# State scan: GpSimd's product with B and sum into y as one instruction for two slots of the ring

### What is the reference?

```
# per sequence: u, delta are (512 channels, 512 steps); Bm, Cm are (16 states, 512 steps)
A = -exp(A_log)                                    # (channels, 16)
def step(state, xs):                               # state (channels, 16)
    d_t, B_t, C_t, u_t = xs
    dA = exp(d_t[..., None] * A)
    state = state * dA + (d_t * u_t)[..., None] * B_t[:, None, :]
    y_t = einsum('ben,bn->be', state, C_t)
    return state, y_t
...
y = y + D[None, :, None] * u
y = y * silu(z)
```

### What was edited?

GpSimd's product and sum of two neighbouring slots (two channel blocks of the same state) become one instruction of 1024 elements. The row of B is read twice by a broadcast in the free axis. GpSimd's counts (`dbu`, `ysum`) go by pairs; ScalarE and VectorE still work slot by slot. The products run two pairs ahead instead of three slots, and the pieces in GpSimd's order are halved, with its part of the tail from pair 27 (slot 54) on.

```diff
-AHEAD = 3
+WIDE = 2
+WIDES = SLOTS // WIDE
+RING_WIDES = RING // WIDE
+AHEAD = 2
-SCAN_TAIL = 53
+SCAN_TAIL = {"pool": 27, "act": 53, "pe": 53, "dve": 53}
...
-    "pool": pieces(("scan", 53, 9), ("ln_q", 0, 1), ("gate_z", 0, 1), ("scan", 62, 2), ("scan_end", 0, 1), ("soft", 0, 1),
-        ("gate_z", 1, 1), ("smooth1", 0, 1), ("weights", 0, 1), ("scan_go", 0, 1), ("ln_x", 0, 1), ("scan", 0, 6), ("smooth2", 0, 1),
-        ("scan", 6, 11), ("ln_f", 0, 1), ("scan", 17, 36)),
+    "pool": pieces(("scan", 27, 4), ("ln_q", 0, 1), ("gate_z", 0, 1), ("scan", 31, 1), ("scan_end", 0, 1), ("soft", 0, 1),
+        ("gate_z", 1, 1), ("smooth1", 0, 1), ("weights", 0, 1), ("scan_go", 0, 1), ("ln_x", 0, 1), ("scan", 0, 3), ("smooth2", 0, 1),
+        ("scan", 3, 5), ("ln_f", 0, 1), ("scan", 8, 19)),
...
-            def dbu(b, i):
-                n, e = divmod(i, T)
+            def dbu(b, g):
+                n, e = divmod(g * WIDE, T)
+                at = g % RING_WIDES * WIDE
                 if n == 0:
-                    after(pool, "du_g", b, e + 1)
+                    after(pool, "du_g", b, e + WIDE)
                 after(pool, "evB", b, n + 1)
-                after(pool, "ysum", b, i - RING + 1)
-                if i == RING - 2:
+                after(pool, "ysum", b, g - RING_WIDES + 1)
+                if g == RING_WIDES - 1:
                     after(pool, "smooth1_p", b, 2)
-                nc.gpsimd.tensor_tensor(ring[:, i % RING, :], du[:, e, :], Bs[:, n % 2, :], ALU.mult).then_inc(sems["dbu"], 1)
+                nc.gpsimd.tensor_tensor(ring[:, at:at + WIDE, :], du[:, e:e + WIDE, :],
+                                        Bs[:, n % 2, :].unsqueeze(1).broadcast_to([P, WIDE, L]), ALU.mult).then_inc(sems["dbu"], 1)
...
-            def add_up(b, i):
-
-                n, e = divmod(i, T)
-                after(pool, "cmul", b, i + 1)
-                if i == 0:
+            def add_up(b, g):
+
+                e = g * WIDE % T
+                at = g % RING_WIDES * WIDE
+                after(pool, "cmul", b, (g + 1) * WIDE)
+                if g == 0:
                     after(pool, "y_init", b, T)
-                if n:
-                    after(pool, "ysum", b, i - T + 1)
-                nc.gpsimd.tensor_tensor(y[:, e, :], y[:, e, :], ring[:, i % RING, :], ALU.add).then_inc(sems["ysum"], 1)
-
-            def scan(b, when, i):
-                if i + AHEAD < SLOTS:
-                    dbu(b, i + AHEAD)
-                if i:
-                    add_up(b, i - 1)
+                if g * WIDE >= T:
+                    after(pool, "ysum", b, g - T // WIDE + 1)
+                nc.gpsimd.tensor_tensor(y[:, e:e + WIDE, :], y[:, e:e + WIDE, :], ring[:, at:at + WIDE, :], ALU.add).then_inc(sems["ysum"], 1)
+
+            def scan(b, when, g):
+                if g + AHEAD < WIDES:
+                    dbu(b, g + AHEAD)
+                if g:
+                    add_up(b, g - 1)
...
             def evac_b(b, n):
...
-                after(act, "dbu", b, (n - 1) * T)
+                after(act, "dbu", b, (n - 1) * T // WIDE)
...
             def scan(b, when, i):
                 after(dve, "exp", b, i + 1)
-                after(dve, "dbu", b, i + 1)
+                after(dve, "dbu", b, i // WIDE + 1)
```

More of the change, by code:

```diff
@@ L106, with is_late @@
 ONCE = {"weights", "load_w"}
-def is_late(stage, k):
-    return stage in LATE or (stage == "scan" and k >= SCAN_TAIL)
+def is_late(name, stage, k):
+    return stage in LATE or (stage == "scan" and k >= SCAN_TAIL[name])
 TAKES = {"ctx_t": [CK], "in_proj": [1] * T, "x_proj": [1], "y_add": [T], "dt_proj": [T], "cmax1": [1, 1], "xt_x": [T], "smooth1": [2], "hid": [1] * DK,
@@ L154 @@
        "x_proj_p": 1, "x_proj_a": 1, "x_proj_v": 6, "dt_proj_p": T, "dt_proj_a": 2 * T + 3, "soft_v": 1, "soft_g": 2 * T,
-       "evB": NS, "castB": NS, "castC": NS, "exp": SLOTS, "scan": SLOTS, "cmul": SLOTS, "dbu": SLOTS, "ysum": SLOTS,
+       "evB": NS, "castB": NS, "castC": NS, "exp": SLOTS, "scan": SLOTS, "cmul": SLOTS, "dbu": WIDES, "ysum": WIDES,
        "y_gate_v": 2, "y_add_p": T, "y_add_v": T, "y_init": T,
@@ L316, in walk @@
             for s, k in ORDER[name]:
-                if not is_late(s, k):
+                if not is_late(name, s, k):
                     stages[s](0, FIRST, k)
@@ L322, in walk @@
                         continue
-                    stages[s](b - 1 if is_late(s, k) else b, LOOP, k)
+                    stages[s](b - 1 if is_late(name, s, k) else b, LOOP, k)
             for s, k in ORDER[name]:
-                if is_late(s, k):
+                if is_late(name, s, k):
                     stages[s](B - 1, LAST, k)
@@ L442, in scan_go @@
                     dbu(b, i)
-            def add_up(b, i):
-                n, e = divmod(i, T)
-                after(pool, "cmul", b, i + 1)
-                if i == 0:
-                    after(pool, "y_init", b, T)
-                if n:
-                    after(pool, "ysum", b, i - T + 1)
-                nc.gpsimd.tensor_tensor(y[:, e, :], y[:, e, :], ring[:, i % RING, :], ALU.add).then_inc(sems["ysum"], 1)
-            def scan(b, when, i):
-                if i + AHEAD < SLOTS:
-                    dbu(b, i + AHEAD)
-                if i:
-                    add_up(b, i - 1)
+            def add_up(b, g):
[3 more added lines that the diff above has]
+                if g == 0:
+                    after(pool, "y_init", b, T)
+                if g * WIDE >= T:
[6 more added lines that the diff above has]
+                    add_up(b, g - 1)
             def scan_end(b, when, piece):
-                add_up(b, SLOTS - 1)
+                add_up(b, WIDES - 1)
             def weights(b, when, piece):
@@ L1099, in y_gate @@
                 after(dve, "gate_z_a", b, hi)
-                after(dve, "ysum", b, SLOTS)
+                after(dve, "ysum", b, WIDES)
                 nc.vector.tensor_tensor(y[:, lo:hi, :], y[:, lo:hi, :], hb[:, lo:hi, :], ALU.mult).then_inc(sems["y_gate_v"], 1)
```

### What does the profiler show before the change?

One profiled execution on the slowest core, in us unless ns is written; L12 is line 12 of the kernel. 1 busy time (PEld: TensorE's weight loads), 2 busy tenths in 40 slices (PEclk: granted clock), 3 DMA queues, 4 the chain that ended last, 5 costly groups with the idle time before them and its releaser, 6 DMA issues.

```text
span 1263.9 us, 13340 instructions
## 1 busy us (share of the span) xinstructions
PE 906.3 (72%) x3956; PEld 502.4 (40%) x3956; DVE 937.1 (74%) x1148; ACT 644.4 (51%) x922; POOL 779.0 (62%) x625
## 2 busy tenths in 40 slices
PE   4423247797948488987858588988857588889588
PEld 2212126363325235554334235554234335555243
DVE  4789998869387988678387998678487998687311
ACT  2566346645726345836726345837626345847120
POOL 0158789976162779987171779987171779997000
PEclk9656558898788578988887678989887678999779
DMA  7303000000000002210100001310000000300000
GB/s 214 133 1 133 0 17 1 4 30 1 34 0 1 1 1 92 92 37 1 34 0 1 1 1 62 122 37 1 7 27 1 1 1 35 133 1 1 1 0 34
DMA packets 25806, 40.80 MB, mean 32 GB/s; under 512 B 7076, under 2 KB 9672, under 8 KB 25208
## 3 DMA queue, kind: packets, MB, share of 16 engines
q1 hardware_dynamic: 25720, 39.80, 9.0%
HBM read 35.60 MB, written 4.19 MB: 31 GB/s over the span
## 4 chain that ended last, share of the span: by engine, by line
PE 30%; DVE 21%; issue 19%; POOL 14%; ACT 12%; SPq 2%; DMA 1%; POOLq 0%; DVEq 0%; ACTq 0%
PE main L922 8%; PE main L740 8%; DVE ring L1143 6%; POOL ring L427 5%; POOL y L452 4%; PE main L975 3%; PE main L688 3%; DVE ring L1137 2%; PE main L756 2%; ACT fq L672 2%; POOL ring L434 1%; PE main L763 1%; PE main L770 1%; ACT L672 1%; ACT L573 1%
## 5 line engine op out<-in xcount | busy, mean ns | idle before, releaser
L452 POOL TENSOR_TENSOR y<-y,ring 128x512 f32<-128x512 f32 x256 | 340.9, 1333 | 165.2 <-ACT y L561 87.9
L1143 DVE TENSOR_TENSOR_SCAN ring<-dA,ring 128x512 f32<-128x512 f32 x256 | 310.9, 1216 | 60.5 <-ACT dA L573 55.9
L427 POOL TENSOR_TENSOR ring<-du,Bs 128x512 f32<-128x512 f32 x256 | 344.5, 1348 | 1.0 <-ACT Bs L568 1.0
L573 ACT ACTIVATE dA<-delta,A_c 128x512 f32<-128x512 f32 x256 | 174.1, 689 | 199.8 <-DVE ring L1143 198.9
L922 PE MATMUL main<-late,fq 128*128 128x512 f32 x512 | 234.1, 616 | 0.7 <-ACT fq L672 0.7
L1137 DVE TENSOR_TENSOR ring<-ring,bcC 128x512 f32<-128x512 f32 x256 | 169.1, 662 | 41.6 <-PE bcC L790 41.6
L740 PE MATMUL main<-hb,w_hl 128*128 128x256 f16 x1536 | 182.8, 280 | 18.4 <-ACT fq L672 9.3
L740 PEld LDWEIGHTS main<-hb,w_hl 128*128 128x128 f16 x1536 | 152.9, 101 | 51.0 <-ACT fq L672 12.4
L922 PEld LDWEIGHTS main<-late,fq 128*128 128x128 f32 x512 | 100.4, 198 | 126.8 <-issue 124.7
L434 POOL TENSOR_TENSOR ring<-ring,du 128x512 f32<-128x512 f32 x16 | 23.3, 1456 | 121.0 <-ACT ring L552 121.0
L790 PE MATMUL bcC<-bc,pick 96*128 96x512 bf16 x64 | 28.4, 444 | 63.4 <-DVE ring L1137 63.4
(11 more groups left out here) (230 smaller groups left out, 1330.3 us busy)
## 6 DMA issues: line engine op xcount, KB each, us to landing
late<-in_L_ffn_w_dram SPq DMA_DIRECT2D x5, 4096.0 KB, 15.1
xc<-in_x_dram SPq DMA_DIRECT2D x4, 1024.0 KB, 5.1
fq<-in_fside_BxS2xS_dram SPq DMA_DIRECT2D x4, 1024.0 KB, 5.3
out_dram<-x SPq DMA_DIRECT2D x4, 1024.0 KB, 11.7
c_sb<-in_ctx_dram SPq DMA_DIRECT2D x4, 512.0 KB, 9.9
late<-in_L_ffn_V_dram SPq DMA_DIRECT2D x1, 1024.0 KB, 13.5
late<-in_L_ffn_U_dram SPq DMA_DIRECT2D x8, 128.0 KB, 4.9
y<-in_L_ffn_W_dram SPq DMA_DIRECT2D x1, 1024.0 KB, 6.5
```

The lines of the kernel that those rows point to most:

```text
L427: nc.gpsimd.tensor_tensor(ring[:, i % RING, :], du[:, e, :], Bs[:, n % 2, :], ALU.mult).then_inc(sems["dbu"], 1)
L452: nc.gpsimd.tensor_tensor(y[:, e, :], y[:, e, :], ring[:, i % RING, :], ALU.add).then_inc(sems["ysum"], 1)
L573: nc.scalar.activation(dA[:, i % 2, :], delta[:, e, :], ACT.Exp, scale=A_c[:, e, n:n + 1]).then_inc(sems["exp"], 1)
L1143: nc.vector.tensor_tensor_scan(r, dA[:, i % 2, :], r, 0.0, ALU.mult, ALU.add).then_inc(sems["scan"], 1)
```

### How long did it take before?

| | |
|---|---|
| time before, median of 3 runs | 1261.03 us (1260.99 to 1262.66) |
| the profiled execution, span | 1263.9 us |
| GpSimd (POOL) busy | 779.0 us (62%), 625 instructions |
| VectorE (DVE) busy | 937.1 us (74%), 1148 instructions |
| ScalarE (ACT) busy | 644.4 us (51%), 922 instructions |
| TensorE (PE) busy | 906.3 us (72%), 3956 matmuls |
| chain that ended last, by engine | PE 30%, DVE 21%, issue 19%, POOL 14%, ACT 12% |
| chain, GpSimd's product with B (L427) and sum (L452) | 5% and 4% |

### What did the forecast say?

The limit was taken to alternate: GpSimd's product and sum in some 52 us per sequence, elsewhere VectorE, ScalarE or TensorE. With 8 us off and 10 us on, it forecast 1263 us, range 1252 to 1277 us.

### What happened to the run time?

Slower: a run takes 3.3% more time than it did.

The changed kernel takes 1304.19 us (median of 4 runs, 1302.70 to 1305.43) against 1261.26 us for the kernel before beside it: ratio 1.0328, 95% interval 1.0310 to 1.0346. It is slower by 3.3%, and outside the range of 1252 to 1277 us.

What follows compares the result with a forecast made beforehand.

Steps and rivals of the forecast that it cites:

- GpSimd's longer instructions hold up VectorE: Some VectorE operations wait until GpSimd's instruction ends; doubled width doubles that wait, costing about 2 us per sequence.
- only part of such waits would lie on the chain: Only two or three held-up VectorE operations on the chain per sequence were charged, 0.6 to 1.2 us more each.
- the grain: A pair's first slot comes 1.22 us later: about 0.5 us at the GpSimd-bound stretch's end, 1 us on the last sum.
- the width gives GpSimd nothing: In the GpSimd-bound stretch, 1024 elements were estimated at 2.45 us, the same as a slot's two instructions before.
- the greater lead of the products: Products up to two slots further ahead of the scan may remove waits on VectorE: 2 us per sequence, 8 us gained.
- The direction, slower: Whole kernel: chance 0.44 for slower, against 0.33 for faster and 0.23 for within 0.2%.

### Why was the prediction wrong: the right mechanism, sized at a fifth?

The main cause of the 3.3% is this: while a wide GpSimd instruction runs, VectorE's operations that read two operands from SBUF, and some of a single operand, stand still until it ends, and it now takes 2.34 us instead of 1.26. With the pairs, their order and their waits kept, but each product and sum issued as two instructions of 512 elements, the kernel took 1267.71 us instead of 1304.19 us, and VectorE's busy time fell from 977.8 to 936.0 us, where it had been before (937.1 us). With only the product wide it took 1296.03 us, with VectorE busy for 964.9 us.

The Trainium skill tells the same: its page "SBUF — State Buffer", section "SBUF: two separate sides", has VectorE and GpSimd share one pair of ports under an exclusive lock that the one who starts first holds for its whole instruction. The trace of the changed kernel agrees: an operation of 2 elements, begun 0.06 us after GpSimd's product, took 2.30 us and ended with it. The same page of the Trainium skill, section "Who interferes with whom", leaves out VectorE instructions with at most one SBUF input, outside the 2-port performance modes; here too the trace agrees, as VectorE's product with C, whose other input lies in PSUM, took 662 ns before and 661 ns after.

Point by point:

- That GpSimd's longer instructions hold up VectorE was forecast, from a row in which a tiny operation ended with GpSimd's product. The step that failed is its size: two or three such operations on the chain per sequence at 0.6 to 1.2 us, about 2 us. VectorE's busy time grew by 40.7 us, 10.2 us per sequence. The four operations that add a scaled bias to `xc` (x_keep) alone gave 2.7 us per sequence (1581 to 2250 ns each), the two steps of silu 2.1 us, the smoothing's 2-element operation (`sv`) and the diagonal made from it 2.2 us. The rest is a balance: a clip of 1024 elements with one input rose from 826 to 2362 ns, and some groups fell. One row was taken for the whole; the list of VectorE's groups, by what their inputs are, would have given all the operations that can be held up.
- That only part of such waits would lie on the chain was implied, and it failed too: from the x norm of the loop's second turn to the next one the span grew by 13.8 us and VectorE's busy time by 11.5 us. In the part from the x norm to the f norm VectorE was busy 77 of 89 us before, so a wait in it is paid almost in full: VectorE's work in that part grew by 5.1 us and the part by 5.7 us.
- The losses were added up wrongly: 1.5 us for the grain and 2 us for the waits make 3.5 us per sequence and 14 us in all, where the sum took 2.5 and 10 us. Put right, it gives about 1267 us, still inside the range and 37 us short of the measured time.
- That the width gives GpSimd nothing was off the other way (and 256 instructions disappear, not 512): a slot (a product and a sum over 512 steps) cost 2.37 us instead of 2.45 us, a gain of 3% on GpSimd alone. It did not help, since GpSimd then waited: its sums' waits on VectorE rose from 77.2 to 96.0 us in all.
- That the greater lead of the products would remove waits of GpSimd's sums on VectorE was right in itself: with the pairs kept but issued as instructions of 512 elements those waits fell from 77.2 to 40.8 us in all. The 8 us that the prediction took for it did not show in the time, as that kernel was still 0.35% slower than before (0.21 to 0.50%).
- The cost of the grain (the first slot of a pair late, a sequence's last sum longer) was put at about 1.5 us per sequence, 6 us in all. The same pairs issued as instructions of 512 elements measure all effects of the grain together, gain included, at 0.35%, 4.4 us. What makes it up was not taken apart. One piece can be read in that kernel's trace: a product reuses the ring buffers of the sum just before it and starts some 0.15 us after the end of that sum, so a pair takes 5.10 us instead of 4.90.
- The direction, slower, was the likeliest case by its chance (0.44), and it came in the main from a wait that was named; but the time of 1304 us lies 27 us above the range.

The opposite change did not give the loss back as a gain: with the products and sums of the kernel before split into halves of 256 elements it took 1289.00 us, 2.3% more. The operations of x_keep fell to 1091 ns each, but a slot took 2.74 us of GpSimd's time, and an operation of VectorE stood still for 7 us per sequence behind GpSimd's unbroken row.

### What carries over to other kernels?

The width of a GpSimd instruction is also the wait of those VectorE operations that stand still beside it; where VectorE sets the pace, fewer and wider instructions on GpSimd can slow the kernel while GpSimd's own busy time falls. Before widening one, list VectorE's operations that read two operands from SBUF or take far longer than their size explains, count how many run beside GpSimd, and charge each the added width; compare VectorE's busy time at equal instruction counts afterwards. To learn whether the grouping or the width costs, keep the waits and issue the group as two instructions.

### What did the runs show of the hardware that was not expected?

- VectorE's wait can span many of GpSimd's instructions. With GpSimd's products and sums split into halves, an operation of 4 elements of the TENSOR_SCALAR kind stood for 6.87 us through more than ten back-to-back instructions of 256 elements and ended when GpSimd paused. In the kernel before, the same operation once stood for 5.37 us through instructions of 512 elements, and three times for 0.49 us. By the Trainium skill's rule on the exclusive lock cited above ("SBUF — State Buffer", section "SBUF: two separate sides") one instruction, an estimated 0.7 us from their starts in the trace, would have been expected, and the measurement decides. An unbroken row alone does not cause it: in the same kernel with halves an operation of the same kind with 2 elements, begun 0.06 us after a product in such a row, ended at the next border, after 0.69 us. What decides between the two cases stays open.
- GpSimd's cost per instruction is small but not nothing: starts 0.685 us apart at 256 elements, 1.22 us at 512 and 2.30 us at 1024 (from a product to the sum behind it), in unbroken rows of the same product and sum. Twice the width is thus some 0.14 us short of twice the time, an estimate of the fixed share from these three figures.
